# Routed results stored at fixed addresses, and slot rows gathered by GpSimd, in a kernel with four mixture-of-experts layers

**Profile.** The page is one execution under the profiler, slowest core; times in us unless marked ns, Lnnn a source line. Parts: engine busy times, 40 slices in busy tenths (PEclk is TensorE's granted clock), DMA queues, the critical chain, the costliest instruction groups (busy, mean ns, idle before and its releaser), DMA issues. The chain is left out here.

```text
span 1872.8 us, 28208 instructions
## 1 busy us (share of the span) xinstructions
PE 1484.0 (79%) x7967; PEld 985.7 (53%) x7967; DVE 958.9 (51%) x2680; ACT 515.6 (28%) x1307; POOL 530.3 (28%) x715
## 2 busy tenths in 40 slices
PE   4988678268888888499997453995888888849999
PEld 3677456145555555266664232653566555635556
DVE  3767532367767775221111754222677777732235
ACT  1111023034444444122221000332333323213322
POOL 1233400556657652200001673001112223210033
PEclk9978789579989998699998555997788877859999
DMA  7977734233333321311112321235001001003322
GB/s 233 329 243 243 254 102 119 73 100 96 95 98 104 106 97 49 107 43 46 46 46 96 115 71 56 85 92 186 23 18 32 29 29 32 34 29 85 96 82 82
DMA packets 149526, 182.62 MB, mean 98 GB/s; under 512 B 16322, under 2 KB 133282, under 8 KB 149218
## 3 DMA queue, kind: packets, MB, share of 16 engines
q1 hardware_dynamic: 77604, 90.62, 15.9%
q10 hardware_dynamic: 59488, 56.64, 8.8%
q0 software_dynamic: 12288, 33.57, 5.6%
HBM read 99.24 MB, written 81.53 MB: 97 GB/s over the span
## 5 line engine op out<-in xcount | busy, mean ns | idle before, releaser
L2125 PE MATMUL ps<-ffn_w,work 128*128 (+1 forms) x908 | 338.7, 506 | 9.1 <-DVE work L2237 3.4
L2242 DVE TENSOR_TENSOR work<-work,ps 128x176 f32<-128x176 f32 (+3 forms) x172 | 72.7, 423 | 314.7 <-ACT work L2171 314.7
L271 PE MATMUL ps<-ident,work 128*128 128x128 f32 x472 | 106.6, 311 | 143.2 <-DMA work<-slot_x 61.3
L2125 PEld LDWEIGHTS ps<-ffn_w,work 128*128 128x128 f32 x908 | 163.4, 195 | 105.5 <-issue 76.8
L2144 PE MATMUL ps<-ffn_w,work 128*128 (+3 forms) x798 | 216.3, 390 | 2.2 <-ACT work L2181 1.4
L1050 ACT ACTIVATE ffn_w<-ps 128x512 f32<-128x512 f32 x256 | 147.4, 598 | 182.8 <-PE ps L951 165.4
L1141 DVE TENSOR_REDUCE work<-ps 128x4 f32<-128x1024 f32 (+1 forms) x160 | 156.6, 997 | 52.9 <-PE ps L938 51.4
L271 PEld LDWEIGHTS ps<-ident,work 128*128 128x128 f32 x472 | 58.9, 152 | 199.4 <-issue 164.2
L2171 ACT ACTIVATE work<-ps 128x176 f32<-128x176 f32 (+3 forms) x172 | 66.2, 385 | 351.8 <-PE ps L2125 323.1
L263 POOL TENSOR_TENSOR work<-work,half 128x1 f32<-128x1 f32 x96 | 54.4, 566 | 353.4 <-DVE work L252 353.0
L1959 POOL DMA_INDIRECT slot_x<-xn,slots x128 | 128.0, 1000 | 88.7 <-DVE slots L1932 33.6
(11 more groups left out here) (234 smaller groups left out, 2547.9 us busy)
## 6 DMA issues: line engine op xcount, KB each, us to landing
work<-slot_x SPq DMA_DIRECT2D x156, 128.0 KB, 2.3
slot_y<-work ACTq DMA_DIRECT2D x156, 128.0 KB, 2.5
slot_x<-work ACTq DMA_DIRECT2D x17, 1024.0 KB, 6.7
slot_y<-work ACTq DMA_DIRECT2D x17, 1024.0 KB, 9.4
work<-qk_parts SPq DMA_DIRECT2D x96, 96.0 KB
work<-qk_parts SPq DMA_DIRECT2D x32, 288.0 KB
ffn_w<-in_up SPq DMA_DIRECT2D x16, 512.0 KB, 4.2
ffn_w<-in_down SPq DMA_DIRECT2D x56, 128.0 KB, 5.4
```

The source lines that it names most:

```text
L271: mm = nc.tensor.transpose(ps[:, bank, at + k * P:at + (k + 1) * P], src[:, k * P:(k + 1) * P], ident[:])
L2125: mm = nc.tensor.matmul(ps[:, bank, 0:n], xT[u][:, k, :], w, start=(k == 0), stop=(k == KC - 1))
L2242: nc.vector.tensor_tensor(silu[u], silu[u], up_part(u), ALU.mult).then_inc(h_ready.sem, 1)
```

**Timings so far.**

| | us |
|---|---|
| median of 3 runs | 1868.19 |
| lowest, highest | 1866.24, 1871.28 |
| profiled execution, its own time | 1874.63 |
| span in its profile | 1872.8 |
| TensorE busy | 1484.0 (79%) |
| VectorE busy | 958.9 (51%) |
| ScalarE busy | 515.6 (28%) |
| GpSimd busy | 530.3 (28%) |

**Task.**

```python
x = x + jnp.tanh(g_xattn[0]) * _L0_xattn_ref(_layernorm(x, axis=-1), ctx_2048, ...)
x = x + jnp.tanh(g_ffn[0]) * _L0_ffn_ref(_layernorm(x, axis=-1), ...)
...
# _L0_ffn_ref
logits = jnp.dot(xf, w_gate)
top_logits, top_idx = jax.lax.top_k(logits, K)
weights = jax.nn.softmax(top_logits, axis=-1)
sort_order = jnp.argsort(top_idx.reshape(-1))
sorted_x = jnp.take(xf, sort_order // K, axis=0)
h0 = jax.lax.ragged_dot(sorted_x, wi_0, group_sizes)
h1 = jax.lax.ragged_dot(sorted_x, wi_1, group_sizes)
out_sorted = jax.lax.ragged_dot(jax.nn.silu(h0) * h1, wo, group_sizes)
out = jnp.take(out_sorted, jnp.argsort(sort_order), axis=0).reshape(-1, K, d)
out = jnp.einsum('tkd,tk->td', out, weights)
```

**Modification.** The result of tile c is stored at rows 128 c to 128 c + 127 of `slot_y`, which has 39 x 128 rows instead of 17408, and is no longer zeroed; `slot_x` still is. A new index `y_slots`, made on VectorE in the seventh tile of each routed stage, leads each token to its results, and the gathers of results use it. The rows of a tile are fetched from `slot_x` by GpSimd with an indirect DMA, by an index of 128 x 39 rows that VectorE makes, into four buffers in turn instead of two; SyncE has no part in a routed stage any more. The table of experts is made after the table of rows and has a signal of its own. The shared feed-forward becomes a function of its own with the same work.

```diff
                     def blank_slots(j):
-                        for slot in (slot_x, slot_y):
-                            act.dma_start(slot[0:E * REGION].rearrange("(e c p) d -> c p e d", e=E, p=P)[j],
-                                          zeros.unsqueeze(1).to_broadcast([P, E, D])).then_inc(zeros_out[j // 4].up(), 16)
+                        act.dma_start(slot_x[0:E * REGION].rearrange("(e c p) d -> c p e d", e=E, p=P)[j],
+                                      zeros.unsqueeze(1).to_broadcast([P, E, D])).then_inc(zeros_out[j // 4].up(), 16)
...
                         if i == T - 4:
-                            for slot in (slot_x, slot_y):
-                                act.dma_start(slot[E * REGION:SLOT_ROWS].rearrange("(t p) d -> p t d", p=P),
-                                              zeros.unsqueeze(1).to_broadcast([P, E, D])).then_inc(zeros_out[3].up(), 16)
+                            act.dma_start(slot_x[E * REGION:SLOT_ROWS].rearrange("(t p) d -> p t d", p=P),
+                                          zeros.unsqueeze(1).to_broadcast([P, E, D])).then_inc(zeros_out[3].up(), 16)
...
                             nc.gpsimd.indirect_dma_start(
                                 y_buf[:, a, :], None, slot_y,
-                                bass.IndirectOffsetOnAxis(ap=slots[:, a, j:j + 1], axis=0)).then_inc(y_in.up(), 16)
...
             if layer == 0 and t % 4 == 0:
-                pool.wait_ge(zeros_out[t // 4].sem, zeros_out[t // 4].at(8 if t < T - 4 else 10))
+                pool.wait_ge(zeros_out[t // 4].sem, zeros_out[t // 4].at(4 if t < T - 4 else 5))
...
+            def rows_of_tiles():
+                then(nc.vector.scalar_tensor_tensor(out=held, in0=row("iota8"), scalar=-float(REGION), in1=count[:],
+                                                    op0=ALU.mult, op1=ALU.add))
+                then(nc.vector.tensor_tensor(many, held.unsqueeze(2).to_broadcast([P, E, T]),
+                                             row("iota_k").unsqueeze(1).to_broadcast([P, E, T]), ALU.is_gt))
+                then(nc.vector.tensor_reduce(tiles_of, many, AX.X, ALU.add))
+                nc.vector.tensor_scalar(spare, tiles_of, -float(P), float(REGION), ALU.mult, ALU.add)
+                then(nc.vector.tensor_tensor_scan(tiles_to, ones[:, 0:E], tiles_of, 0.0, ALU.mult, ALU.add))
+                then(nc.vector.tensor_tensor(passed, row("iota_j").unsqueeze(2).to_broadcast([P, SLOT_TILES, E]),
+                                             tiles_to.unsqueeze(1).to_broadcast([P, SLOT_TILES, E]), ALU.is_ge))
+                then(nc.vector.tensor_tensor(skipped, passed, spare.unsqueeze(1).to_broadcast([P, SLOT_TILES, E]), ALU.mult))
+                then(nc.vector.tensor_reduce(row_f, skipped, AX.X, ALU.add))
+                nc.vector.tensor_tensor(tile_rows[:], row_f, row("iota_row"), ALU.add).then_inc(tables_made.up(), 1)
+
+            def experts_of_tiles():
+                then(nc.vector.tensor_reduce(expert_f, passed, AX.X, ALU.add))
+                nc.vector.tensor_scalar(tile_expert[:], expert_f[0:1, :], float(E - 1), None, ALU.min).then_inc(experts_made.up(), 1)
+
+            def slots_of_y():
+                then(nc.vector.tensor_copy(slot_all, slots[:].rearrange("p a t -> p (a t)")))
+                then(nc.vector.tensor_tensor(behind, slot_all.unsqueeze(2).to_broadcast([P, TOP * T, E]),
+                                             row("region_end").unsqueeze(1).to_broadcast([P, TOP * T, E]), ALU.is_ge))
+                then(nc.vector.tensor_tensor(behind, behind, spare.unsqueeze(1).to_broadcast([P, TOP * T, E]), ALU.mult))
+                then(nc.vector.tensor_reduce(ahead, behind, AX.X, ALU.add))
+                then(nc.vector.tensor_tensor(y_slots[:].rearrange("p a t -> p (a t)"), slot_all, ahead, ALU.subtract))
+
+            return rows_of_tiles, experts_of_tiles, slots_of_y
...
-                    sp.wait_ge(tables_made.sem, tables_made.at(1))
-                    sp.wait_ge(scattered.sem, all_scattered)
-
-                    def load(i, c):
-
-                        if not (isinstance(i, int) and c < 2):
-                            sp.wait_ge(xT_made.sem, xT_made.at(2 * i + c - 1))
-                        at = sp.value_load(tile_row[0:1, c:c + 1], min_val=0, max_val=SLOT_ROWS - P)
-                        sp.dma_start(xs[c % 2], slot_x[bass.ds(at, P), :]).then_inc(slot_in[c % 2].sem, 16)
-
-                    for c in range(NT):
...
+                    def gather(c):
+                        pool.wait_ge(xT_made.sem, xT_made.at(max(0, c - NX + 1)))
+                        nc.gpsimd.indirect_dma_start(
+                            xs[c % NX], None, slot_x,
+                            bass.IndirectOffsetOnAxis(ap=tile_rows[:, c:c + 1], axis=0)).then_inc(slot_in[c % NX].up(), 16)
+
+                    send(pool, T - 1, layer)
+                    pool.wait_ge(tables_made.sem, tables_made.at(1))
+                    pool.wait_ge(scattered.sem, all_scattered)
+                    for c in range(NT):
+                        gather(c)
...
-                    def store(i, c):
-                        act.wait_ge(y_ready.sem, y_ready.at(2 * i + c + 1))
-                        at = act.value_load(tile_row[0:1, c:c + 1], min_val=0, max_val=SLOT_ROWS - P)
-                        act.dma_start(slot_y[bass.ds(at, P), :], y[c % 2]).then_inc(slot_out[c % 2].sem, 16)
...
+                    def take_rows(c):
+                        u = c % 2
+                        act.wait_ge(y_made.sem, y_made.at(c + 1))
+                        act.wait_ge(slot_out[u].sem, slot_out[u].at(c // 2))
+                        nc.scalar.copy(y[u], ps[:, Y + u, 0:D]).then_inc(y_ready.up(), 1)
+                        act.wait_ge(y_ready.sem, y_ready.at(c + 1))
+                        act.dma_start(slot_y[c * P:(c + 1) * P, :], y[u]).then_inc(slot_out[u].up(), 16)
+
+                    gap_exps(act)
                     nc.scalar.activation(table_call[:], half[:], ACT.Silu)
-                    silu_of(0, 0)
-                    over_steps(act, step_of)
-                    if not shared:
-                        take_rows(0, NT - 1)
-                        store(0, NT - 1)
-                        y_ready.up(NT)
-                        for u in range(2):
-                            n = (NT + 1 - u) // 2
-                            slot_out[u].up(n)
-                            act.wait_ge(slot_out[u].sem, slot_out[u].at(n))
...
+                    for c in range(NT):
+                        if c + 2 < NT:
+                            take_turned(c + 2)
+                        if c + 1 < NT:
+                            multiply(c + 1)
+                        if c == 3:
+                            weights(dve)
+                        if c == 6:
+                            slots_of_y()
```

More of the change, by code:

```diff
@@ L164, in build @@
         x_in, x_more_in, x_rest_in = sig("x_in", 16), sig("x_more_in", 16), sig("x_rest_in", 16)
-        slot_in = [sig(f"slot_in{u}", 16) for u in range(2)]
+        slot_in = [sig(f"slot_in{u}", 16, 0) for u in range(4)]
         slot_out = [sig(f"slot_out{u}", 16) for u in range(2)]
@@ L1967, in tile_tables @@
             expert_f, row_f = carve(SLOT_TILES), carve(SLOT_TILES)
+            slot_all, behind, ahead = carve(TOP * T), carve(TOP * T, E), carve(TOP * T)
             def then(ins):
[L1970 to L1975, removed]
@@ L2019, in weigh, with routed_feed_forward @@
             return gaps, exps, weights
[L2022 removed]
+        def routed_feed_forward(layer):
             used[0] = 0
             all_scattered = scattered.at(TOP)
[L2028 removed]
+            m = HIDDEN[layer]
             cs = chunks(m)
[L2030 removed]
+            NT, NX = SLOT_TILES, 4
             wide = 2 * m > 512
[L2032 removed]
+            xs = [carve(D) for _ in range(NX)]
             xT = [carve(KC, P) for _ in range(2)]
@@ L2057, in feed_forward @@
-            with nc.Block() as block:
[L2058 to L2065, removed]
-                    sp.wait_ge(tables_made.sem, tables_made.at(1))
-                    sp.wait_ge(scattered.sem, all_scattered)
-                    def load(i, c):
-                        if not (isinstance(i, int) and c < 2):
-                            sp.wait_ge(xT_made.sem, xT_made.at(2 * i + c - 1))
-                        at = sp.value_load(tile_row[0:1, c:c + 1], min_val=0, max_val=SLOT_ROWS - P)
-                        sp.dma_start(xs[c % 2], slot_x[bass.ds(at, P), :]).then_inc(slot_in[c % 2].sem, 16)
-                    for c in range(NT):
-                        load(0, c)
-                    for u in range(2):
-                        slot_in[u].up((NT + 1 - u) // 2)
+            gaps, gap_exps, weights = weigh(layer)
@@ L2081, in _, with gate_bank, up_part @@
+            rows_of_tiles, experts_of_tiles, slots_of_y = tile_tables()
+            def gate_bank(c):
+                return 1 + 2 * (c % 2)
+            def up_part(c):
```

(214 more changed lines are left out.)

173 lines of the change are left out of this document (39 added, 134 removed).

**Outcome.** Run time went down by 1.0%.

| | before | after |
|---|---|---|
| median, us | 1872.37 (19 runs) | 1853.39 (19 runs) |
| lowest, highest, us | 1859.23, 1882.49 | 1845.31, 1864.24 |
| ratio, 95% interval | | 0.9897 (0.9875 to 0.9919) |
| span of the profiled execution, us | 1872.8 | 1844.0 |

The change makes the kernel faster by 1.0%: 19 us, with 15 to 23 us in the interval. The 19 runs of before take in the three known to the prediction, whose median was 1868.19 us; the others were measured beside the changed kernel. The two profiled executions differ by 28.8 us, more than the medians do, so the difference of the traces is not all due to the change.

The account below looks back on a forecast made before the run. The prediction took TensorE and VectorE to set the pace in the first attention stage and TensorE to be nearly always busy in the routed tiles; -1 + 3 - 2.5 - 2 + 1 = -1.5 us gave about 1866.5 us, within 1856 to 1876.

Parts of the forecast that it names:

- the 39 tiles run with TensorE nearly always busy: Four routed stages: TensorE is nearly always busy through the 39 tiles, so only the edges of a stage are open.
- the freed ScalarE: Within the routed stages' tiles: ScalarE is freed of work, but TensorE hardly waits for it; minus 2 us.
- The zeros: First attention stage: dropping 17 writes of 1 MB of zeros, issued by ScalarE, takes 1 us off.
- The gather's later landing: Start of each routed stage: the first load, now a GpSimd gather, loses 0.8 us, four times; plus 3 us.
- The address read before the last store of each stage: End of each routed stage: dropping the read between copy and store gains about 0.6 us, at four ends; minus 2.5 us.
- The new index of results: Tile 6 of each routed stage: five VectorE operations may hold TensorE for some tenths; plus 1 us.
- The strongest way to slower: Routed stages: 39 GpSimd gathers each, landing slower or disturbing VectorE, cost 0.1 us a tile over 156 tiles; 1880 us.

**Why the prediction was wrong.**

**The outcome and its main cause.** Forecast was 1866.5 us, no change to speak of, within 1856 to 1876; against a median of 1872.37 before, 1853.39 us were measured, a ratio of 0.9897 (0.9875 to 0.9919). The main cause is the tile loop of the first routed stage, which fell from 89.2 to 77.5 us. It had two limits close together: a tile's load, which could not start before one of two buffers was free, and ScalarE's queue, where a register read for the store's address delayed the next tile's activation. With four buffers alone, in the kernel before, the stage took 86.1 us; with two buffers and stores at fixed addresses, 86.5 us; with four buffers and fixed addresses it took 77.5 us by the gather and 76.7 us by loads from SyncE. The two gains alone are 3.1 and 2.7 us, and together 11.7 us or more. TensorE, busy for 88% of the time in that stage before (70.90 of 81 us), was busy for 97% after. The rest of the 19 us lies in the other three routed stages, 3.0 us in all, and in the end of the first attention stage, about 3 us.

**The step that failed** is the one that said that the 39 tiles run with TensorE nearly always busy, so that only the edges of a routed stage are open, and that put the freed ScalarE within the tiles at 2 us for all stages. It was true of three stages (97 to 99% busy) and not of the first (70.90 of 81 us). The prediction's reason was that TensorE hardly waits for ScalarE; such waits are small one by one, and the stage's sum of idle time was left out. The four routed stages gained 14.7 us in all between first load and last store. The two further buffers were put at nothing, without a reason: the prediction doesn't speak of them.

**Why the waits by name misled.** The limit of ScalarE appears by name in none of TensorE's larger waits; TensorE waits for VectorE, whose queue is held up by the wait for ScalarE's activation. ScalarE was 36% busy by the profile (29.15 of 81 us, and 28.15 of 79 us with four buffers alone), but issues and register reads are not counted: with four buffers alone, so with the loads out of the way, its activation, its copies, the read and the issue filled 1.85 us of each 1.85 us step. The Trainium skill, in Perfetto Trace Analysis, section Identifying the Most-Contended Engine, says to find the limiting engine by occupancy, the time spent executing, and that for ScalarE it is also a fair measure of how close the engine is to its roofline; this trace disagrees for an engine that also issues DMAs behind register reads, full at 36%. The Trainium skill, in Perfetto Trace Analysis, section Optimization Strategy, says that the same gap repeating over a stretch on the engine that should be saturated can mean too few buffers, and the first half of what was found here agrees with it: with four buffers instead of two and nothing else, no wait of TensorE for a load was left in that stage.

**The zeros**, 17 writes of 1 MB to the table of results that the change drops, taken at 1 us: the first attention stage ended 3.6 us earlier in the two traces of before and after, and 2.5 us earlier in the mean of three traces with the writes against four without. With the writes put back into the changed kernel the ratio was 0.991 (0.9866 to 0.9954), not to be told from 0.9897. So the gain is small, as was said, if somewhat above the estimate. One reason may be that the 17 writes that stay got cheaper too: in the traces with all 34 their issue held ScalarE for up to 3.2 to 3.7 us, and in those with 17 for 0.6 us at most. What that alone gives was not measured.

**The gather's later landing**, on GpSimd instead of a load by SyncE, priced at 0.8 us at each of four stage starts: from the issue of the first load to the first turn it took 2.93, 3.00, 2.95 and 2.87 us instead of 2.21, 2.33, 2.22 and 2.22 us, 2.8 us in all. This was right. With SyncE loading in the changed kernel it took 2.31, 2.32, 2.21 and 2.24 us, and the whole kernel 0.9901 (0.9866 to 0.9936) of the time before, not to be told from the 0.9897 with the gather.

**The address read before the last store of each stage**, priced at 0.6 us: the store follows the copy's end by 0.03 us, instead of 0.70 to 0.82 us. Right. With a read put back alone before every store, of a value that the store doesn't use, the first routed stage took 4.6 us more and each of the others 0.9 to 1.3 us more, and the kernel's ratio became 0.9963 (0.9932 to 0.9993).

**The new index of results**, priced at 1 us: beside it TensorE waited 0.59 and 0.51 us for VectorE in the first routed stage, and two stores that follow it are 3.18 us apart against a median of 1.69, so it cost about 1.5 us there. In the other three stages, whose tiles are longer, no wait of TensorE over 0.3 us stands beside it. Right in size.

**The strongest way to slower**, 0.1 us a tile lost by gathers on GpSimd over 156 tiles, did not come: with four buffers no tile of the loop waits for one. (Its time was given as 1880 us; 15.6 us on top of 1866.5 would be 1882.)

**What stays open.** The second attention stage took 440.5 us in the trace of after and 449.5 us before. In seven traces it lies between 440 and 455 us and goes with its time at the lower level of TensorE's clock, 1.2 GHz (141 to 151 us in the four shortest, 156 to 176 us in the three longest). The three longest are the kernel before, the one with four buffers alone and the one with two buffers and fixed addresses, which are also the three whose first routed stage took over 86 us; whether that is chance or a cause was not tried. The medians give the 9 us no support: without the three later attention stages the two traces differ by 18.2 us, where the medians differ by 19, and for the five kernels of the experiments the same sum lies within 2.1 us of what the ratio of the medians gives.

How the cost of ScalarE's queue divides was seen only in part. The read alone, put back, cost 4.6 us of the stage, about half of the 9.5 us between the kernel with four buffers alone (86.1 us) and the changed one with loads from SyncE (76.7 us). The rest goes with a store whose address comes from a register: the copy's end and the store's issue are 0.14 us further apart there than with the read alone, and the step is longer by as much. No run changed that one thing by itself.

**What to carry to other kernels.**

Price a stage by the idle time of the engine that should set its pace, in that stage alone (81 us less 70.90), before asking which wait it is; a sum of many small waits with different names is still the room that a change can take. An engine's busy share leaves out its DMA issues and register reads, so look in its timeline whether the next instruction starts where the last issue ends. Where two limits lie within a few per cent of each other, taking away either shows a quarter of the gain, and a test of one alone refutes neither.

**What the runs showed of the hardware.**

A store whose address came from a register read was issued 0.70 us in the median after the copy that it follows (0.69 to 1.00), against 0.56 us with a read whose value it doesn't use, and 0.03 us at a fixed address without a read. Such a store of 128 KB landed 2.5 us after its issue in the median, and one at a fixed address after 1.7 us; whether the register or the place in the table makes the difference was not tried. The issue of a 1 MB write held ScalarE for 0.6 us at most in a kernel with 17 of them, and for up to 3.2 to 3.7 us in kernels with 34.

An indirect gather of 128 rows by GpSimd landed after 2.7 us in the median, and a load of as many rows by SyncE after 2.0 to 2.3 us. The Trainium skill, DMA: Bandwidth & Descriptors, table Specifications, gives about 1 us and 0.6 us to the first byte for the two paths; the difference measured here, 0.4 to 0.7 us, is of that size, but it is one of landing times, and of a gather against a plain load.
